# Mamba's depthwise convolution: one tap's product of two channel blocks moved from VectorE to ScalarE

### What is the reference?

```python
x = x + 0.5 * ffn(layernorm(x))            # 8 experts, top 2
x = x + mixer(layernorm(x))
x = x + 0.5 * ffn(layernorm(x))

# inside the mixer (mamba2), the part that the change touches:
xpad = jnp.pad(xBC, ((0, 0), (D_CONV - 1, 0), (0, 0)))          # D_CONV = 4
conv = sum((conv_w[:, k] * xpad[:, k:k + l, :] for k in range(D_CONV))) + conv_b
xBC = jax.nn.silu(conv)                                           # 512 channels
```

### What does the change do?

For channel blocks 1 and 2 ScalarE writes the last tap's product (input scaled by a weight per partition) into `CV`; VectorE then adds the other three taps, and waits for that product on a new semaphore `m_tap`. The product of block 1 stands in ScalarE's order behind the softplus exponential `exp_a`, that of block 2 behind the copies `xt_(k, 3)` and `copy_g(k, 0)`. Block 0 stays on VectorE with four instructions, with the last tap first. The shorter VectorE loop has 49 chained instructions per turn in place of 53.

```diff
-POOL_PER, DVE_PER = 62, 53
+POOL_PER, DVE_PER = 62, 49
...
+            def tap(k, u, b):
+
+                wait(act, m_xc, QT * (k - 1) + b + 1)
+                act.wait_ge(m_xr, NX * k + b + 1)
+                act.activation(CV[:, b, :], XR[u][:, b, 3:515], ACT.Copy, scale=sm("convw")[:, 4 * b + 3:4 * b + 4]
+                               ).then_inc(m_tap, 1)
+
...
                     sz(n, v, 3)
                     exp_a(n)
+                    tap(n, v, 1)
                 if back2:
                     h_T(k - 2)
                 if now:
                     xt_(k, 3)
                     copy_g(k, 0)
+                if ahead:
+                    tap(n, v, 2)
                 if back2:
                     gate(k - 2, 0)
...
                 w = sm("convw")[:, 4 * b:4 * b + 4]
-                link(dve.tensor_scalar(CV[:, c, :], XR[u][:, b, 0:512], w[:, 0:1], None, ALU.mult))
-                for t in (1, 2):
+                if b == 0:
+                    link(dve.tensor_scalar(CV[:, c, :], XR[u][:, b, 3:515], w[:, 3:4], None, ALU.mult))
+                else:
+                    dve.wait_ge(m_tap, (NX - 1) * k + b)
+                for t in (0, 1):
                     link(dve.scalar_tensor_tensor(CV[:, c, :], XR[u][:, b, t:t + 512], w[:, t:t + 1],
                                                   CV[:, c, :], ALU.mult, ALU.add))
-                dve.scalar_tensor_tensor(CV[:, c, :], XR[u][:, b, 3:515], w[:, 3:4],
+                dve.scalar_tensor_tensor(CV[:, c, :], XR[u][:, b, 2:514], w[:, 2:3],
                                          CV[:, c, :], ALU.mult, ALU.add).then_inc(m_cvd, 1)
```

More of the change, by code:

```diff
@@ L299, in macaron @@
          m_nw, m_h, m_hn, m_hT, m_ht, m_ga, m_up, m_sg, m_at, m_dn, m_xh, m_fx, m_set, m_sqh, m_alog, m_diag, m_wT,
-         m_wt, m_fold, m_cw, m_hist) = (
+         m_wt, m_fold, m_cw, m_hist, m_tap) = (
             sem("m_" + n) for n in
             ("un unT ut ip xr z sz cvd cvp xc va ee rd da col c3 e3 sl tx r xt cm ex xd xw mt y st s u gy gt gc o sq seed"
-             " nw h hn hT ht ga up sg at dn xh fx set sqh alog diag wT wt fold cw hist").split())
+             " nw h hn hT ht ga up sg at dn xh fx set sqh alog diag wT wt fold cw hist tap").split())
         block = ctx.enter_context(nc.Block())
```

### What does the profiler show before the change?

The page is one execution under the profiler, slowest core; times in us unless marked ns, Lnnn a source line. Parts: engine busy times, 40 slices in busy tenths (PEclk is TensorE's granted clock), DMA queues, the critical chain, the costliest instruction groups (busy, mean ns, idle before and its releaser), DMA issues. The chain is left out here.

```text
span 1549.5 us, 34173 instructions
## 1 busy us (share of the span) xinstructions
PE 1292.7 (83%) x9115; PEld 1126.5 (73%) x9116; DVE 1005.1 (65%) x3131; ACT 824.5 (53%) x2094; POOL 770.2 (50%) x1169
## 2 busy tenths in 40 slices
PE   4489999999567889997999999997760999999960
PEld 4379999999355676775767777775450999999960
DVE  6734554777487688888888888886353455447552
ACT  4346666665444555664656566662440566666630
POOL 0776376174635643443444444441137751771766
PEclk9999999999778899999999999999955999999985
DMA  9533343243000000000000000000002332442452
GB/s 348 235 102 113 92 120 118 79 122 93 24 8 14 14 15 1 1 1 1 1 2 0 1 0 1 0 0 1 0 23 65 104 107 79 124 120 83 122 163 76
DMA packets 119155, 99.80 MB, mean 64 GB/s; under 512 B 13552, under 2 KB 107760, under 8 KB 118640
## 3 DMA queue, kind: packets, MB, share of 16 engines
q1 hardware_dynamic: 102640, 64.72, 13.8%
q0 software_dynamic: 16384, 33.59, 7.6%
HBM read 47.40 MB, written 50.86 MB: 63 GB/s over the span
## 5 line engine op out<-in xcount | busy, mean ns | idle before, releaser
L428 POOL DMA_INDIRECT arena<-ys,pos x256 | 245.0, 957 | 231.0 <-DMA ys<-arena 149.5
L416 POOL DMA_INDIRECT xs<-arena,pos x256 | 246.5, 963 | 158.2 <-issue 77.4
L923 PE MATMUL bank<-arena 128*128 128x128 f32 x2432 | 299.8, 277 | 2.3 <-ACT arena L616 2.3
L948 PE MATMUL bank<-W,arena 128*128 x2432 | 296.6, 275 | 1.0 <-DVE arena L1435 1.0
L1435 DVE TENSOR_SCALAR arena<-bank,arena 128x128 f32<-128x128 f32 x608 | 171.2, 344 | 188.5 <-PE bank L923 145.7
L923 PEld LDWEIGHTS bank<-arena 128*128 128x128 f32 x2432 | 286.6, 194 | 3.8 <-ACT arena L616 3.8
L948 PEld LDWEIGHTS bank<-W,arena 128*128 128x128 f32 x2432 | 283.5, 192 | 1.3 <-issue 1.3
L625 ACT ACTIVATE arena<-W 128x516 f32 x304 | 177.2, 641 | 64.0 <-ACT arena L631 43.7
L631 ACT ACTIVATE arena<-bank,arena 128x128 f32<-128x128 f32 x608 | 172.5, 374 | 2.5 <-PE bank L923 2.5
L616 ACT ACTIVATE arena<-bank 128x256 f32<-128x256 f32 (+1 forms) x152 | 62.0, 408 | 195.8 <-PE bank L907 163.0
L1454 DVE TENSOR_TENSOR arena<-bank,B 128x128 f32<-128x128 f32 x304 | 73.9, 284 | 68.9 <-PE bank L948 66.6
(11 more groups left out here) (216 smaller groups left out, 2413.0 us busy)
## 6 DMA issues: line engine op xcount, KB each, us to landing
arena<-xs SPq DMA_DIRECT2D x152, 128.0 KB
ys<-arena SPq DMA_DIRECT2D x152, 128.0 KB
xs<-arena SPq DMA_DIRECT2D x1, 4096.0 KB, 27.9
xs<-arena,pos POOLq DMA_INDIRECT x256, 2.2
arena<-ys,pos POOLq DMA_INDIRECT x256, 2.5
out<-X SPq DMA_DIRECT2D x8, 512.0 KB, 5.3
xs<-arena SPq DMA_DIRECT2D x1, 3072.0 KB, 35.8
xs<-arena SPq DMA_DIRECT2D x1, 2560.0 KB, 13.3
```

What stands on the lines that cost most here:

```text
L416: pool.indirect_dma_start(out=xs[c], out_offset=bass.IndirectOffsetOnAxis(ap=pos[g][:, w, t:t + 1], axis=0), in_=XN[:, BEGIN[c] + t, :], i ...
L428: pool.indirect_dma_start(out=rows[:, w, :], out_offset=None, in_=ys[c], in_offset=bass.IndirectOffsetOnAxis(ap=pos[c % GROUPS][:, w, t:t ...
L923: last = pe.matmul(psHid[par][a][:, h * P:(h + 1) * P], w1c[2 * r + a][:, h * P:(h + 1) * P], xT[par][:, a * P:(a + 1) * P], start=True, s ...
L948: last = pe.matmul(psOut[par][:, a * P:(a + 1) * P], Hh[par][:, h, a * P:(a + 1) * P], W2[:, ds(e[a], 1), h, :], start=(h == 0), stop=(h = ...
```

### What were the times without the change?

| | before |
|---|---|
| time, median of 3 runs | 1551.94 us (1550.75 to 1552.97) |
| the profiled execution: time, and its span | 1551.4 us, 1549.5 us |
| PE (TensorE matmul) busy in the span | 1292.7 us (83%) |
| DVE (VectorE) busy | 1005.1 us (65%) |
| ACT (ScalarE) busy | 824.5 us (53%) |
| POOL (GpSimd) busy | 770.2 us (50%) |
| from 600 to 650 us: PE, DVE, ACT busy | 48.73, 40.78, 29.12 of 50.00 us |
| from 900 to 1000 us: PE, DVE, ACT busy | 94.69, 85.28, 60.94 of 100.00 us |
| from 450 to 500 us: PE, DVE, ACT busy | 31.74, 38.45, 19.84 of 50.00 us |

### Did it help?

The edit hardly moved the run time (-0.35%).

The kernel after takes 1545.62 us (median of 20 runs) where the kernel before takes 1551.87 us (20 runs): 6.25 us or 0.40% less by the medians. The ratio of the two is put at 0.9965, 95% interval 0.9953 to 0.9977. The forecast was 1547.5 us.

A forecast was written before the change was run, and what follows sets the result against it. TensorE was taken to set the pace in the steady steps, with VectorE counting only where TensorE waits for it. Gains of 2 and 4 us less about 1.5 lost gave 4.5 us: 1547.5 us, range 1541 to 1553.

The forecast's parts named there:

- ScalarE pays nearly nothing: On ScalarE, two scaled copies a step, like an operation of 0.69 us, fit gaps of 0.78 and 2.68 us.
- The feared way to a slower kernel: ScalarE's products delay the gate's chain 0.3 us in each of 16 steps; about 1556 us, slower given 0.09.
- Most of the 17 us is slack: VectorE's queue loses 1.06 us a step, 17 us in all, and most of it does not shorten the kernel.
- The saving of block 1: Behind block 1 VectorE already idles 0.54 us for the gate's SiLU, so that saving becomes a longer wait.
- The term of 2 us for the loop: Where TensorE waits for VectorE's gated product, about 4 such waits in the mixer shorten, 2 us in all.
- block 2's saving: 0.53 us a step on VectorE, reaching TensorE where VectorE comes late to the gated product.
- The term for the first steps: TensorE's four waits for the last convolved block, 21.8 us, shorten 1 us each, some 4 us, less GpSimd's share.

### Why was the prediction right, and which of its terms were not?

The main cause of the 6.25 us: two products a step, 1.06 us, left VectorE's queue, and in the steps written out ahead of the loop this shortened the mixer. With the change in those steps alone the kernel took 1545.78 us against 1551.19 us, 5.4 us less; with the change in the loop alone 1550.96 us, nothing that can be measured. In the traces these steps take 334.5 to 336.2 us in the three kernels without the change there, and 325.9 to 327.6 us in the five with it. TensorE runs the same 1484 matmuls in all of them; the profile has it busy 274.2 to 277.0 us without the change and 267.2 to 268.9 us with it, at a mean granted clock of 0.89 to 0.90 and 0.91 to 0.92, a mixture of full and half speed. Its idle time is 57.5 us without the change (62.0 us in the trace of the kernel before, where one step took 48 us instead of 43 us) and 58.3 to 58.9 us with it. So the gain is TensorE's work done at full speed for more of the time, and hardly shorter waits. How VectorE's shorter queue brings the higher clock is open.

- "ScalarE pays nearly nothing" was right. Its two products of 0.71 us fell into the gaps; made alone, into a tile that nobody reads, they left the time at 1552.23 us (ratio 1.0007, interval 0.9997 to 1.0018). The feared way to a slower kernel, a delayed gate, did not come about.
- "Most of the 17 us is slack" was right in its effect, but only half of the reason was seen. The saving of block 1 did become a longer wait for the gate's SiLU, 8.8 us in eight steps where it was 4.9 us.
- The term of 2 us for the loop failed in its way. It said that block 2's saving shortens TensorE's wait for the gated product at the start of a turn of the loop; that wait is 1.42 us before and after. VectorE came earlier to the loop's branch and stood idle there: 2.1 to 2.3 us a turn after, 1.3 to 1.5 us before, put down to "issue", that is, to no other engine. The prediction followed block 2's saving straight to TensorE's wait and left out this idle time, which stands between the two. Its size is not settled: with the change in the loop alone the kernel took 0.2 us less, with an interval from 3.6 us less to 0.9 us more, and in the traces seven steps of the loop are 1.8 to 2.1 us shorter, by a way that was not isolated.
- The term for the first steps was too small and named the wrong way. It let both savings shorten TensorE's waits for the last convolved block, 4 us less some 1.5 us that GpSimd takes back, 2.5 us, where the run with these steps alone measured 5.4 us. But those waits, 21.8 us before, are 22.1 us after, and in the two partial kernels (changed in the loop alone, and in the first steps alone) they are 19.9 and 22.0 us; what became shorter is TensorE's busy time, by 9.6 us between these two. Nor is the gain VectorE's 1.06 us in each step: between the partial kernels the second to fifth step became 3.5, 1.3, 1.1 and 2.2 us shorter, while the sixth and seventh, at full speed in both, took 38.25 and 38.88 us without and 38.26 and 38.93 us with the change.
- The idle time at the branch is the larger thing that the prediction did not see. With eight redundant waits a turn taken out and all arithmetic kept, VectorE's turn is 329 instructions instead of 337, the idle time is gone and the kernel takes 1538.7 us. With VectorE's half of the change alone, no product made and two blocks' last weight left out, a turn of 333 instructions gives 1538.5 us and one of 337, by four more waits, 1550.1 us. From the loop's branch to the first instruction of a new turn the traces have 3.1 to 3.4 us in the kernel before (341 instructions) and 3.3 to 3.4 us in the kernel after, and 1.1 us in the two short ones. So the change did not lengthen the stall; VectorE met it with less work left to fill it, 1.2 us behind the branch instead of 1.8 us. The stall goes with a fetch of code: from 800 to 1010 us the kernels with it fetch 12 packets of 8 KB of instructions, the two without it none.
- The Trainium skill, "Runtime: NRT & Kernel Launch", section "Instruction fetch mechanics", says that a taken branch whose target isn't in the current window of two pages, each of 256 instructions, stalls until the page is fetched. The traces agree that the branch waits for a fetch: before and after, a packet starts 1.0 to 1.3 us behind the branch, and the new turn 2.1 to 2.4 us behind that. A window of two such pages has room for a turn of 337 instructions as for one of 333, unless the turn begins so late in a page that only the longer one reaches into a third. The traces don't show where in the pages a turn begins, and it was not varied by itself, so whether the length alone decides is open.

So the forecast of 4.5 us came near to 6.25 us partly by luck: of its two ways to a gain, shorter waits of TensorE in the loop and in the first steps, neither shows in the traces, and by the runs of the parts its loop term was too large (2 us for 0.2 us) and its first-steps term too small (2.5 us for 5.4 us). The kernel after without the stall is 12.9 us under the kernel before; what the kernel before would gain from a shorter turn alone was not tried.

Open: the shorter early steps are worth 8.6 to 9.1 us in the traces and 5.4 us in the times. A part goes again behind the last start of a step: from there to the mixer's last output it is 114.1 us after and 115.2 us with the first steps alone, but 110.9 to 111.9 us in the others, and over the first 100 us of it the granted clock is 0.94 and 0.93, against 0.95 to 0.97 in the others. Why was not tried. VectorE's half alone with the longer turn idles 3.0 to 3.3 us at the branch, more than the kernel after with its equally long turn; there another fetch starts 0.3 to 0.5 us ahead of the one that the turn waits for, which then takes 0.8 to 0.9 us instead of 0.3 to 0.6 us. What puts it there was not tried.

### What carries over to other kernels?

Work taken from an in-order engine is worth something only up to its next wait, so look at each idle entry that stands between the saving and the wait it should shorten, also those put down to "issue". In a loop with a long body the number of instructions, waits and their register steps included, can be a cost of its own: here four added waits a turn cost 11.6 us, more than the moved products gave back, and taking out waits that another one already implied was worth 7 us. The packets of the instruction queue tell whether a loop fetches its code again in each turn. When two halves of a change are measured alone and one beats the whole, look for what else differs between them before blaming the other half.

### What was not expected of the hardware?

VectorE's loop fetched its code again in every turn when the turn was 337 or 341 instructions long, five packets of 8 KB a turn, and not at all when it was 329 or 333. With the fetch it was 3.1 to 3.5 us from the branch to the next turn's first instruction (3.9 to 4.1 us in the kernel with VectorE's half and four more waits), without it 1.1 us; what shows as idle time is less, for VectorE first finishes what it has: 1.3 to 1.5 us with 341 instructions, 2.0 to 2.3 us with 337 (3.0 to 3.3 us in that kernel). TensorE's granted clock in a stretch full of waits moved with the other engines' timing: 0.72, 0.75 and 0.78 in three early stretches without the change, 0.80, 0.86 and 0.83 with it, and there the gain went with it.
